# First attention stage: contexts divided in token layout, token sums in two banks, head maxima and key norms moved ahead

### Which function is being tuned?

```python
h = layernorm(x) * (1 + ca) + sa                      # x: 4 x 512 x 128
q, k, v = heads(h @ Wq.T + bq), heads(h @ Wk.T + bk), heads(h @ Wv.T + bv)   # 16 heads of 8
logits = einsum('bhld,hdf->bhlf', k, W0) - 0.5 * sum(k * k, -1)              # 64 features
alpha = softmax(logits.reshape(B, H, L * NF))         # over tokens and features of a head
N, D = einsum('bhlf,bhld->bhfd', alpha, v), sum(alpha, axis=2)
phi = softmax(einsum('bhld,hdf->bhlf', q, W0), axis=-1)
num, den = einsum('bhlf,bhfd->bhld', phi, N), einsum('bhlf,bhf->bhl', phi, D)
x = x + ga * (merge_heads(num / (den + 1e-6)) @ Wo.T + bo)
h = layernorm(x) * (1 + cb) + sb
x = x + gb * six_layers(h)
```

### What was edited?

Four things are done in the first stage. (1) The contexts, with their denominators as columns, are turned back to tokens on partitions (q_back), where VectorE takes 16 reciprocals for each token and multiplies them in; the quotient is turned again (ctx_turn), copied by ScalarE and multiplied by an output matrix of 128 rows in place of two padded ones. (2) The token sums go to two banks, each with its own reduction, and VectorE, not ScalarE, makes the masked copy. (3) The sum of key maxima and norms reads the norms from PSUM, without the copy. (4) The head maximum's spread, the weighing and the sums stand earlier in the engines' lists. The constants lose the selecting matrix. The diff is cut to its core:

```diff
@@ -127,20 +127,20 @@
     "tensor": [("mod", 0), ("h_turn", 0), ("rows", 0), ("proj_k", 0), ("rows", 1), ("k_logits", 0), ("k_logits", 1),
                ("proj_q", 0), ("k_logits", 2), ("k_logits", 3), ("k_logits", 4), ("k_logits", 5), ("key_norm", 0),
                ("k_logits", 6), ("k_logits", 7), ("q_logits", 0), ("q_logits", 1), ("proj_v", 0), ("q_logits", 2),
-               ("q_logits", 3), ("head_max", 0), ("q_turn", 0), ("q_turn", 1), ("q_logits", 4), ("q_logits", 5),
-               ("head_spread", 0), ("q_turn", 2), ("q_turn", 3), ("n_sum", 0), ("q_turn", 4), ("n_turn", 0),
-               ("q_ctx", 0), ("q_den", 0), ("q_turn", 5), ("q_ctx", 1), ("out", 0), ("q_den", 1), ("q_ctx", 2), ("out", 1),
-               ("q_den", 2), ("out", 2)],
+               ("q_logits", 3), ("head_max", 0), ("q_turn", 0), ("head_spread", 0), ("q_turn", 1), ("q_logits", 4),
+               ("q_logits", 5), ("q_turn", 2), ("n_sum", 0), ("n_sum", 1), ("q_turn", 3), ("q_turn", 4), ("n_turn", 0),
+               ("q_ctx", 0), ("q_turn", 5), ("q_back", 0), ("q_ctx", 1), ("ctx_turn", 0), ("q_back", 1), ("out", 0),
+               ("q_ctx", 2), ("ctx_turn", 1), ("q_back", 2), ("out", 1), ("ctx_turn", 2), ("out", 2)],
     "scalar": [("h_turn", 0), ("proj_k", 0), ("rows", 0), ("rows", 1), ("k_logits", 0), ("k_logits", 1), ("proj_q", 0),
                ("k_logits", 2), ("k_logits", 3), ("key_norm", 0), ("k_logits", 4), ("k_logits", 5), ("k_logits", 6),
                ("k_logits", 7), ("k_exp", 0), ("q_exp", 0), ("k_exp", 1), ("q_exp", 1), ("k_exp", 2), ("q_turn", 0),
-               ("q_turn", 1), ("q_exp", 2), ("k_exp", 3), ("weigh", 0), ("q_exp", 3), ("q_turn", 2), ("q_turn", 3),
-               ("q_exp", 4), ("n_sum", 0), ("q_turn", 4), ("n_turn", 0), ("q_exp", 5), ("q_ctx", 0), ("q_turn", 5),
-               ("q_ctx", 1), ("q_ctx", 2)],
+               ("q_turn", 1), ("q_exp", 2), ("k_exp", 3), ("weigh", 0), ("q_turn", 2), ("q_exp", 3), ("q_turn", 3),
+               ("q_exp", 4), ("q_turn", 4), ("n_turn", 0), ("q_exp", 5), ("q_ctx", 0), ("q_turn", 5),
+               ("q_ctx", 1), ("ctx_turn", 0), ("q_ctx", 2), ("ctx_turn", 1), ("ctx_turn", 2)],
     "vector": [("rows", 0)] + [("k_logits", i) for i in range(8)] + [
-               ("q_logits", 0), ("key_norm", 0), ("q_logits", 1), ("head_max", 0), ("q_logits", 2), ("proj_v", 0),
-               ("head_spread", 0), ("q_logits", 3), ("weigh", 0), ("q_logits", 4), ("n_sum", 0), ("q_logits", 5),
-               ("q_den", 0), ("out", 0), ("q_den", 1), ("out", 1), ("q_den", 2), ("out", 2)],
+               ("q_logits", 0), ("key_norm", 0), ("q_logits", 1), ("head_max", 0), ("q_logits", 2), ("head_spread", 0),
+               ("proj_v", 0), ("weigh", 0), ("q_logits", 3), ("q_logits", 4), ("n_sum", 0), ("n_sum", 1), ("q_logits", 5),
+               ("q_back", 0), ("q_back", 1), ("out", 0), ("q_back", 2), ("out", 1), ("out", 2)],
 }
...
@@ -385,12 +378,10 @@
                 elif kind == "key_norm":
 
                     tr.filled(dve, kind, i)
-                    nc.vector.tensor_copy(ksum[:], tr.bank(kind, i)[:, 0:NT * H1]).then_inc(tr.read(kind, i), 1)
                     dve.wait_ge(mk_done, 2 * NT)
-                    tr.emptied(dve, "key_norm", 0)
                     nc.vector.tensor_tensor(mks[:].rearrange("p t h -> p (t h)"), mk[:].rearrange("p t h -> p (t h)"),
-                                            ksum[:], ALU.add).then_inc(mks_done, 1)
-                    dve.wait_ge(mks_done, 1)
+                                            tr.bank(kind, i)[:, 0:NT * H1], ALU.add).then_inc(tr.read(kind, i), 1)
+                    tr.emptied(dve, kind, i)
                     nc.vector.tensor_reduce(mkt[:], mks[:].rearrange("p t h -> p h t"), AX.X, ALU.max)\
                         .then_inc(mkt_ready, 1)
...
                 elif kind == "n_sum":
 
                     tr.filled(dve, kind, i)
-                    nc.vector.tensor_reduce(nr[:], tr.bank(kind, i)[:, 0:2 * P].rearrange("p (f x) -> p f x", x=NF),
+                    nc.vector.tensor_reduce(nr[:, i], tr.bank(kind, i)[:, 0:P].rearrange("p (f x) -> p f x", x=NF),
                                             AX.X, ALU.add).then_inc(k_summed, 1)
-                    dve.wait_ge(k_summed, 1)
-                    nc.vector.tensor_tensor(nr[:], nr[:], eps, ALU.mult).then_inc(nr_ready, 1)
-                elif kind == "q_den":
+                    dve.wait_ge(k_summed, i + 1)
+                    nc.vector.tensor_tensor(nr[:, i], nr[:, i], eps, ALU.mult).then_inc(nr_ready, 1)
+                    dve.wait_ge(nr_ready, i + 1)
+                    for f in range(2):
+                        ins = nc.vector.tensor_scalar(nT[:, 2 * i + f], tr.bank(kind, i)[:, f * NF:(f + 1) * NF],
+                                                      diag[:, f:f + 1], nr[:, i, f:f + 1], ALU.mult, ALU.add)
+                    ins.then_inc(tr.read(kind, i), 1)
+                elif kind == "q_back":
 
                     tr.filled(dve, kind, i)
-                    nc.vector.reciprocal(rd[:, i], tr.bank(kind, i)[:, 0:2 * P]).then_inc(tr.read(kind, i), 1)
-                    tr.emptied(dve, kind, i)
-                    nc.vector.tensor_tensor(rd[:, i], rd[:, i], cT[:, i], ALU.mult).then_inc(ctx_ready, 1)
+                    own = tr.bank(kind, i)[:, 0:2 * P].rearrange("p (g x) -> p g x", x=VCOLS)[:, :, 0:2 * (DH1 + 1)]\
+                        .rearrange("p g (k x) -> p g k x", k=2)
+                    nc.vector.reciprocal(rd[:, i], own[:, :, :, DH1]).then_inc(rd_ready, 1)
+                    dve.wait_ge(rd_ready, i + 1)
+                    nc.vector.tensor_tensor(cx[:, i].rearrange("p (g k d) -> p g k d", g=HP, k=2), own[:, :, :, 0:DH1],
+                                            rd[:, i].unsqueeze(3).broadcast_to([P, HP, 2, DH1]), ALU.mult)\
+                        .then_inc(tr.read(kind, i), 1)
                 elif kind == "out":
...
                     tr.free(pe, kind, i)
-                    for b in range(2):
-                        for t in range(NT):
-                            for g in range(4):
-                                last = nc.tensor.matmul(tr.bank(kind, i)[VCOLS * g:VCOLS * (g + 1), b * P:(b + 1) * P],
-                                                        vext[:, t * HP + 4 * b + g],
-                                                        lg[:, t, (4 * b + g) * P:(4 * b + g + 1) * P],
-                                                        start=(t == 0), stop=(t == NT - 1), skip_group_check=True)
+                    for t in range(NT):
+                        for g in range(4):
+                            last = nc.tensor.matmul(tr.bank(kind, i)[VCOLS * g:VCOLS * (g + 1), 0:P],
+                                                    vext[:, t * HP + 4 * i + g],
+                                                    lg[:, t, (4 * i + g) * P:(4 * i + g + 1) * P],
+                                                    start=(t == 0), stop=(t == NT - 1), skip_group_check=True)
                     last.then_inc(tr.full, 1)
                 elif kind == "n_turn":
                     tr.emptied(pe, "n_sum", 0)
+                    tr.emptied(pe, "n_sum", 1)
                     tr.free(pe, kind, i)
                     for b in range(2):
                         last = nc.tensor.transpose(tr.bank(kind, i)[:, b * P:(b + 1) * P],
...
                     last.then_inc(tr.full, 1)
-                elif kind == "q_den":
-
+                elif kind == "q_back":
                     tr.emptied(pe, "q_ctx", i)
-                    pe.wait_ge(in_c, 16)
                     tr.free(pe, kind, i)
-                    nc.tensor.matmul(tr.bank(kind, i)[:, 0:2 * P], spread, cT[:, i], start=True, stop=True)\
-                        .then_inc(tr.full, 1)
+                    for b in range(2):
+                        last = nc.tensor.transpose(tr.bank(kind, i)[:, b * P:(b + 1) * P], cT[:, i, b * P:(b + 1) * P],
+                                                   ident)
+                    last.then_inc(tr.full, 1)
+                elif kind == "ctx_turn":
+                    tr.emptied(pe, "q_back", i)
+                    tr.free(pe, kind, i)
+                    nc.tensor.transpose(tr.bank(kind, i)[:, 0:P], cx[:, i], ident).then_inc(tr.full, 1)
                 elif kind == "out":
-                    pe.wait_ge(ctx_ready, i + 1)
+                    tr.emptied(pe, "ctx_turn", i)
                     pe.wait_ge(in_rest, 16)
                     tr.free(pe, kind, i)
-                    for b in range(2):
-                        last = nc.tensor.matmul(tr.bank(kind, i)[:, 0:D], rd[:, i, b * P:(b + 1) * P],
-                                                att[:, A_O + b * D:A_O + (b + 1) * D], start=(b == 0), stop=(b == 1))
-                    last.then_inc(tr.full, 1)
+                    nc.tensor.matmul(tr.bank(kind, i)[:, 0:D], cxT[:, i], att[:, A_O:A_O + D],
```

(34 more changed lines are left out.)

### What does the profiler show before the change?

The page is one execution under the profiler, slowest core; times in us unless marked ns, Lnnn a source line. Parts: engine busy times, 40 slices in busy tenths (PEclk is TensorE's granted clock), DMA queues, the critical chain, the costliest instruction groups (busy, mean ns, idle before and its releaser), DMA issues. The chain is left out here.

```text
span 429.9 us, 10808 instructions; the slowest of 8 cores (426.6 to 429.9 us)
## 1 busy us (share of the span) xinstructions
PE 372.8 (87%) x3915; PEld 262.7 (61%) x3915; DVE 308.0 (72%) x685; ACT 312.1 (73%) x580; POOL 236.0 (55%) x189
## 2 busy tenths in 40 slices
PE   4957665899999999999999999999999999998574
PEld 2425332575767667576766757676675767667463
DVE  2773759678778787877878787787878778783602
ACT  2654114498797979879897988979798797976532
POOL 7440106576666577466675746865586666545110
PEclk9966559799999999999999999999999999998966
DMA  8920003045316353063440447413544321303000
GB/s 183 336 89 2 0 2 98 0 109 117 81 50 188 95 135 87 8 176 115 119 131 8 112 143 120 144 37 85 163 105 122 80 51 50 90 11 95 7 2 6
DMA packets 16756, 38.16 MB, mean 89 GB/s; under 512 B 3264, under 2 KB 4928, under 8 KB 15936
## 3 DMA queue, kind: packets, MB, share of 16 engines
q1 hardware_dynamic: 16704, 37.47, 32.9%
HBM read 19.17 MB, written 0.20 MB: 45 GB/s over the span
## 5 line engine op out<-in xcount | busy, mean ns | idle before, releaser
L754 POOL TENSOR_TENSOR ts<-u 128x1024 f32<-128x1024 f32 x36 | 84.9, 2360 | 63.9 <-DVE u L924 63.5
L1023 PE MATMUL pH<-w,xT 128*128 128x512 f32 x144 | 76.8, 622 | 2.4 <-ACT xT L805 2.4
L759 POOL TENSOR_TENSOR ts<-ts,rs 128x1024 f32<-128x1024 f32 x36 | 67.8, 1904 | 10.9 <-DVE rs L914 10.9
L921 DVE TENSOR_TENSOR u<-pH,tab 128x512 f32<-128x512 f32 x72 | 49.6, 688 | 27.5 <-ACT sq L812 26.9
L765 POOL TENSOR_TENSOR pr<-pr,den 128x512 f32<-128x512 f32 x36 | 36.9, 1044 | 55.8 <-DVE den L949 55.8
L812 ACT ACTIVATE sq<-pH 128x512 f32<-128x512 f32 x72 | 42.4, 592 | 9.5 <-PE pH L1023 9.1
L924 DVE TENSOR_TENSOR u<-pH,tab 128x512 f32<-128x512 f32 x72 | 49.0, 680 | 0.0
L1032 PE MATMUL pT<-consts,ts 128*128 128x128 f32 x288 | 43.2, 286 | 4.9 <-POOL ts L759 4.9
L1069 PEld LDWEIGHTS pT<-pBD,vp 128*64 128x64 f32 x1152 | 37.8, 146 | 13.3 <-ACT pBD L861 13.3
L795 ACT ACT_TABLE_LOAD x35 | 44.9, 1283 | 0.6
L841 ACT ACTIVATE qBD<-pT 64x512 f32<-64x512 f32 x72 | 42.6, 592 | 3.6 <-PE pT L1032 2.7
(11 more groups left out here) (153 smaller groups left out, 630.7 us busy)
## 6 DMA issues: line engine op xcount, KB each, us to landing
vp<-vb SPq DMA_DIRECT2D x108, 128.0 KB, 2.4
w<-in_Wqkv SPq DMA_DIRECT2D x6, 1536.0 KB, 8.3
vp<-vb SPq DMA_DIRECT2D x60, 64.0 KB, 2.0
ffn<-in_ffn SPq DMA_DIRECT2D x6, 537.0 KB, 8.4
wo<-in_Wo SPq DMA_DIRECT2D x6, 512.0 KB, 7.2
rows<-in_rows SPq DMA_DIRECT2D x6, 192.0 KB, 6.5
att<-in_att SPq DMA_DIRECT2D x1, 384.0 KB, 5.8
consts<-in_consts SPq DMA_DIRECT2D x1, 384.0 KB, 10.3
```

Of the source, the lines that this page charges most:

```text
L754: nc.gpsimd.tensor_tensor(ts[:, i], u1[:, i], u2[:, i], ALU.add).then_inc(added[i], 1)
L759: nc.gpsimd.tensor_tensor(part, part, bcast(rs[:, i * H:(i + 1) * H], DH), ALU.mult)\
L921: nc.vector.tensor_tensor(u1[:, j, cols].rearrange("p (h d) -> p h d", d=DH), bank[:].rearrange("p (h d) -> p h d", d=DH), over_heads(tab[ ...
L1023: nc.tensor.matmul(ring.bank(kind, m, i)[:], xT[:, l % 2, t * P:(t + 1) * P], w[:, l % 2, c * HALF:(c + 1) * HALF], start=True, stop=True) ...
```

### What were the times without the change?

| | us |
|---|---|
| time, median of 3 runs (lowest to highest) | 432.2 (431.21 to 433.56) |
| time of the profiled execution | 431.67 |
| its span on the slowest core, core 0 | 429.9 |
| spans of all cores | 426.6 to 429.9 |
| end of the first stage's last VectorE step, core 0 | 57.04 |

### What was predicted before the run?

No single engine was taken to bound the rewritten stretch, a dependent chain mostly at TensorE's lower clock. Some 6 us from the tail and 2 ahead of it, together 8, took 432.2 to 424.0 us, 8 in 10 between 421.5 and 427.5.

### Faster or slower?

The kernel now needs 2.6% less time.

The changed kernel takes 420.87 us (median of 4 runs, 420.14 to 422.08) against 432.23 us; the ratio is 0.9738, with a 95% interval of 0.9703 to 0.9773. The profiled execution took 422.08 us, the longest of the four, with spans of 414.2 to 420.3 us and core 7 as the slowest.

The account below looks back on a forecast made before the run.

Parts of the forecast that it names:

- the tail's term: First stage, first context copy to the end: three serial division rounds of about 4.8 us shortened, some 6 us less.
- the about 10 us that were forecast: First stage, from the first context copy to the end after the change: about 10 us, against 16.2 before.
- The layers are unchanged and start that much earlier: Layers after the first stage: same work, starting 8 us earlier, since nothing later waits on an absolute time.
- a lower clock in the layers: Layers: a mean clock 0.08 lower would eat the gain and more, near 435 us; chance of slower 0.03.
- The 2 us ahead of the tail: First stage before the tail: earlier weighing and sums, partly offset by q_turn 4, bring the first context product 2 us forward.
- the weighing: Ahead of the tail: with the head spread no longer behind q_logits 5, weighing and token sums start some 3 us earlier.
- The sum of key maximum and norm: Ahead of the tail: with one operand in PSUM it should take 0.2 us instead of 1.71, and its copy falls away.

### Why was the prediction right in direction and too small?

- **The main cause is the tail, as predicted.** VectorE divided 256 columns for each tile and awaited each tile's output before the next division, three rounds of 4.8 us. With the division in token layout and the next tile's division ahead of the output, and nothing else changed, the kernel took 423.8 us, 8.0 of the 11.4 us less, and the stretch from the first reciprocal to the stage's end fell from 14.07 to 6.90 us. With only the order changed that stretch took 11.63 us, and with only the layout (and the new work ahead of it) 10.42: either alone gives about half of the fall at most.
- **The step that failed is the tail's term: 6 us, and it measured 7.4.** That is the mean core's stretch from the first context copy to the stage's end, 15.64 before and 8.22 us after. The prediction stepped through the orders at the lower of TensorE's two clock levels, as read from core 0, where the old tail took 16.16 us at a granted clock of 0.50. At one clock the term was nearly right: at 1.00 the old tail, with unread products put on TensorE to lift its clock, took 14.10 us and the new one 7.49 on three cores, 6.6 less; and the about 10 us that were forecast came out as 9.8 on core 7, which spent some two thirds of its tail at the lower level. But the clock moved with the change: its mean over the cores, from the first reciprocal to the stage's end, rose from 0.60 to 0.93. It was 0.64 with only the order changed and 0.67 with only the layout; why both together keep it up, no run shows.
- **"The layers are unchanged and start that much earlier" failed too.** They start earlier, but they also took 1.0 us less, 370.7 for 371.7, where the prediction had put nothing. Its rival, a lower clock in the layers, came out the other way round: the mean granted clock of a core over its span rose from 0.944 to 0.966 (0.945 in 24 other executions of the kernel before). TensorE's time at the lower level after the first stage fell from 27.2 to 21.7 us; over the 56 core traces of seven kernels the layers' length rises by 0.25 us for each us of it (correlation 0.93). Putting unused products on TensorE in the old tail, with no other change, brought the layers to 370.7 as well and the time to 429.3 us, so the clock is worth about 2 us here, in the tail and the layers together. It can't carry the 11. The layers' 1 us rests on a single traced execution of the kernel before and is no closer than that.
- **The 2 us ahead of the tail were near, by a path that gave some back.** At the first context product, where the prediction counted them, the mean core was 1.6 us earlier after the last key maximum, and at the first reciprocal 1.9. The spread of the head maxima came 4.3 us earlier on core 0 (at 5.0 us for 9.3), but the weighing only 1.4, where some 3 were forecast: ScalarE's list holds the weights' exponential behind the copy of a turn and two other exponentials, and VectorE sat idle for 3.5 us until it came (3.4 on core 7). The turn itself was late: in the new order it takes the PSUM bank of the values, and TensorE waited until VectorE had emptied it, behind the spread (idle for 1.81 us before it on both cores). With the old division put back the kernel took 428.6 us; beside the head's 1.8 us that gain holds 0.4 of the tail and 1.0 of the layers, an effect of the clock on this reading.
- **The sum of key maximum and norm took the 0.2 us that were forecast**, 0.21 with the norms in PSUM. But the 1.71 us with both operands in SBUF were core 0's; over the eight cores it took 0.75 to 1.71, 1.13 on the mean.
- **The sum itself has a slip:** 8 us off 432.2 is 424.2, not 424.0. Cut at the prediction's own points, the mean core gained 1.6, then 7.4 from the first context copy on and 1.0 in the layers, 10.1 with 0.1 between. Of the 1.3 us that the medians show beyond that, 1.1 is that the traced execution of the changed kernel was longer than its three others; in which stretch, no trace shows.

### What carries over to other kernels?

Where one engine alternates between a long element-wise step and a wait for its result's consumer, shorten the step and move the next one ahead of the wait together; here one of the two gave 2.4 or 3.3 us, both gave 7.2, some 0.8 of it through TensorE's clock. Divide where the divisor has one value for each row and group, and broadcast the reciprocal, even if that costs two turns on an engine that was waiting. Price a stage at both of TensorE's clock levels, and on more cores than one: a shorter chain may come with the upper one, as here (0.60 before, 0.93 after), and what follows may gain too.

### What did the runs show of the hardware?

A reciprocal on VectorE took 1.76 us over 256 columns and 0.26 over 16, about 6.3 ns for each further column, where a product over 256 columns took 0.42 us in all.

VectorE's sum of two SBUF operands, 64 columns wide, ended with GpSimd's subtraction beside it, whenever it began: it took 0.55 to 1.72 us and ended 0.07 to 0.09 us after the subtraction on all 32 cores of the four kernels that have it so. In the kernel with only the order of the tail changed, core 1, GpSimd's four ended at 25.98 us and the sum at 26.06 (timeline of VectorE and of GpSimd):

```profile
24.46 1.60 DVE L391 TENSOR_TENSOR mks<-mk,ksum 128x64 f32<-128x64 f32 x1
```

```profile
18.50 7.48 POOL L246 TENSOR_TENSOR lg<-lg,mk 128x1024 f32<-128x1024 f32 x4 [7.14 <-DVE mk L399]
```

In the kernel with the tail alone changed, on core 0, it took only 0.59 us (23.59 to 24.18), and GpSimd's series ended at 24.10 there. With one operand in PSUM it took 0.21 us on all 24 cores of the other three kernels, while the same series ran. The Trainium skill, "SBUF — State Buffer", "Who interferes with whom", says that a VectorE instruction with two SBUF inputs contends with a GpSimd instruction that reads SBUF, and one with at most one SBUF input, outside the two-port modes, does not; the traces of all 56 cores agree.
